# A routed mixture of experts: the fetch of the next tile's weights, who copies the high weights, and where small vectors are loaded

## The edit

Four things change. GpSimd issues the fetch of the low weights of tile i + 2 ahead of the scatter of tile i - 1, and that of tile 0 already near the end of the first mixture. The high weights are copied by ScalarE, in three pieces between its other work. The small vectors are loaded by SyncE at the start of the first mixture. The transposes of the second mixture's weights are spread over the turns, and the last ranking of the first mixture stands one turn earlier, with its scatters. Some buffers share space to make room.

```diff
         load_staged(4)
+        sp.dma_start(small["catb"][:, :], a["itok_B_0_63"].partition_broadcast(NCAT)).then_inc(small["loaded"], 16)
+        sp.dma_start(small["biases"][:, :], a["L1_cond_b"]).then_inc(small["loaded"], 16)
+        ...
         for n in range(NA):
...
-        sp.wait_ge(hi_copied, NTILES)
+        sp.wait_ge(hi_copied, 3 * NTILES)
...
-        def load_weights(i):
-            pool.wait_ge(d_done, (NA + max(i - 2, 0)) * NCH)
+        def load_weights(i, n):
+            pool.wait_ge(d_done, (n + 1) * NCH)
...
             pool.dma_start(wlo[:, slot], low_w[bass.ds(e, 1)].rearrange("o p n -> p (o n)")).then_inc(low_loaded[i % 3], 16)
-            pool.tensor_copy(whi[:, slot], wbig[:, bass.ds(e * WB, WB)]).then_inc(hi_copied, 1)
...
             if n == NA - 1:
                 scatter(LB - 1, 0)
+                scatter(LB - 1, 1)
             accumulate(n)
...
             if n == NA - 3:
                 raise_behind(LB - 1)
-        scatter(LB - 1, 1)
+                for q in range(2):
+                    pool.wait_ge(low_stored[q], 16 * 3 * EB // 2)
+                load_weights(0, NA - 3)
         scatter(LB - 1, 2)
+        scatter(LB - 1, 3)
         raise_behind(LB)
-        scatter(LB - 1, 3)
         for j in range(BPT):
             scatter(LB, j)
-        for q in range(2):
-            pool.wait_ge(low_stored[q], 16 * 3 * EB // 2)
-        for i in range(3):
-            load_weights(i)
+        load_weights(1, NA - 1)
+        load_weights(2, NA - 1)
 
         for i in range(1, NTILES):
+            if i + 2 < NTILES:
+                load_weights(i + 2, NA + i - 1)
             scatter_y(i - 1)
-            if i + 2 < NTILES:
-                load_weights(i + 2)
...
-                if c == 1 and n == NA - 1:
-                    ranks(LB - 1)
...
+            if n == NA - 2:
+                ranks(LB - 1)
...
-            pe.wait_ge(hi_copied, i + 1)
+            pe.wait_ge(hi_copied, 3 * i + 3)
...
+        def high_part(i, k):
+            at, n = ((0, 448), (448, 448), (896, 512))[k]
+            if k == 0:
+                act.wait_ge(d_done, (NA + max(i - 2, 0)) * NCH)
+                if i == EB:
+                    act.wait_ge(table_done, 2)
+                if i >= EB:
+                    chosen_w[i] = act.value_load(table[0:1, 1, i - EB:i - EB + 1], min_val=0, max_val=EB - 1)
+            act.activation(whi[:, i % 3 * WB + at:i % 3 * WB + at + n], wbig[:, bass.ds(chosen_w[i] * WB + at, n)],
+                           ACT.Copy).then_inc(hi_copied, 1)
+
+        for i in range(3):
+            for k in range(3):
+                high_part(i, k)
         round_rows(0)
...
                 rows_silu(i, c)
+                if i and c >= 2 and i + 2 < NTILES:
+                    high_part(i + 2, c - 2)
+                if i > 1 and c == 0 and i + 1 < NTILES:
+                    high_part(i + 1, 2)
                 if c == 1 and i:
                     copy_out(i - 1)
...
-PREP = (9, 11, 13, 14, 15, 16, 17, 27, 29, 31, 32, 33, 34, 35, 45, 47, 49, 50, 51, 52, 53, 63, 64, 65)
+PREP = (13, 15, 17, 21, 23, 25, 27, 29, 31, 33, 35, 39, 41, 43, 45, 47, 49, 51, 53, 57, 59, 61, 63, 65)
...
     @block.sync      # of the inner layers
-        sp.dma_start(catb[:, :], a["itok_B_0_63"].partition_broadcast(NCAT)).then_inc(small_loaded, 16)
-        sp.dma_start(biases[:, :], a["L1_cond_b"]).then_inc(small_loaded, 16)
-        ...
```

More of the change, by code:

```diff
@@ L87, in build_program, with mixtures @@
         layers_loaded = ctx.enter_context(nc.semaphore("layers_loaded"))
+        small = {"loaded": ctx.enter_context(nc.semaphore("small_loaded")), "catb": keep("catb", [NCAT, NB], I32),
+                 "biases": keep("biases", [NCAT, D]), "scale": keep("scale", [P, LAYERS, 2, DH]),
+                 "ln_g": keep("ln_g", [P, LAYERS]), "ln_b": keep("ln_b", [P, LAYERS]), "b2": keep("b2", [P, LAYERS]),
+                 "b1": keep("b1", [P, LAYERS, 2, len(CH)])}
         with ExitStack() as mix:
-            mixtures(nc, a, mix, xT, zT, xh, cst, wbig, idx, ps, y_rows, y_scattered, sel_loaded, layers_loaded)
+            mixtures(nc, a, mix, xT, zT, xh, cst, wbig, idx, ps, y_rows, y_scattered, sel_loaded, layers_loaded,
+                     small)
         with ExitStack() as inner:
-            inner_layers(nc, a, inner, xT, zT, xh, cst, wbig, ps, y_rows, y_scattered, sel_loaded, layers_loaded)
-def mixtures(nc, a, ctx, xT, zT, xh, cst, wbig, idx, ps, y_rows, y_scattered, sel_loaded, layers_loaded):
+            inner_layers(nc, a, inner, xT, zT, xh, cst, wbig, ps, y_rows, y_scattered, sel_loaded, layers_loaded,
+                     small)
+def mixtures(nc, a, ctx, xT, zT, xh, cst, wbig, idx, ps, y_rows, y_scattered, sel_loaded, layers_loaded, small):
     ident = cst[:, C_ID:C_ID + P]
@@ L144, in mixtures @@
     m_buf = sb("m_buf", [P, MR, TILE])
-    gate_p, gate_s = sb("gate_p", [P, NB, EA - 1]), sb("gate_s", [P, NB])
+    gate_p = low[:, 0, 0:NB * (EA - 1)].bitcast(F32).rearrange("p (b e) -> p b e", e=EA - 1)
+    gate_s = sb("gate_s", [P, NB])
     gates = sb("gates", [P, EA, NB])
@@ L159, in mixtures @@
     cnt = sb("cnt", [1, EB])
-    tb = [sb(f"table{k}", [1, EXTRA * EB]) for k in range(2)]
+    tb = [raw[0:1, k, 0:EXTRA * EB] for k in range(2)]
     tiles_of, ends = sb("tiles_of", [1, EB]), sb("ends", [1, EB])
@@ L301, in _, with column @@
         load_staged(4)
+        def column(dst, src):
+            sp.dma_start(dst, src, allow_slow_non_contiguous=True).then_inc(small["loaded"], 16)
+        sp.dma_start(small["catb"][:, :], a["itok_B_0_63"].partition_broadcast(NCAT)).then_inc(small["loaded"], 16)
+        sp.dma_start(small["biases"][:, :], a["L1_cond_b"]).then_inc(small["loaded"], 16)
+        for n, w in enumerate(("L1_ffn_q_scale", "L1_ffn_k_scale")):
+            sp.dma_start(small["scale"][:, :, n, :], a[w].partition_broadcast(P)).then_inc(small["loaded"], 16)
+        column(small["ln_g"][:, :], a["L1_ffn_ln_g"].rearrange("l d -> d l"))
+        column(small["ln_b"][:, :], a["L1_ffn_ln_b"].rearrange("l d -> d l"))
+        column(small["b2"][:, :], a["L1_ffn_b2"].rearrange("l d -> d l"))
+        for n in range(2):
+            for c, cw in enumerate(CH):
+                at = n * HID + c * P
+                column(small["b1"][0:cw, :, n, c], a["L1_ffn_b1"][:, at:at + cw].rearrange("l f -> f l"))
         for n in range(NA):
@@ L723, in copy_out @@
             act.activation(yT, ps[:, O_B[(NA + i) % 2], :], ACT.Copy).then_inc(yT_done, 1)
+        chosen_w = {i: i for i in range(EB)}
+        def high_part(i, k):
[11 more added lines that the diff above has]
+                high_part(i, k)
         round_rows(0)
@@ L867, in make_table @@
             then(dve.tensor_reduce(ends[:, :], grid, AX.X, ALU.add))
-            past = tb[0][:, :].rearrange("p (i e) -> p i e", e=EB)
-            used = tb[1][:, :].rearrange("p (i e) -> p i e", e=EB)
+            past = tb[0].rearrange("p (i e) -> p i e", e=EB)
+            used = tb[1].rearrange("p (i e) -> p i e", e=EB)
             number = cst[0:1, C_TILE:C_TILE + EXTRA]
@@ L921, in _ @@
                 if n == NA - 2:
+                    for k in range(4 * c, min(4 * c + 4, 15)):
+                        choose(LB - 1, k)
+                if n == NA - 1 and c < 2:
                     for k in range(3 * c, 3 * c + 3):
[L923 to L928, removed]
+                        place(LB - 1, k)
+                if n == NA - 1 and c in (1, 2):
+                    for k in range(2 * (c - 1), 2 * (c - 1) + 2):
                         name_rows(LB - 1, k)
-                if n == NA - 1 and c >= 2:
-                    for k in range(3 * (c - 2), 3 * (c - 2) + 3):
-                        place(LB - 1, k)
         remainder(NA - 1, NCH - 1)
@@ L1004, with inner_layers @@
 assert P * FILL * FILLS == SLOTS
-def inner_layers(nc, a, ctx, xT, zT, xh, cst, wbig, ps, y_rows, y_scattered, sel_loaded, layers_loaded):
+def inner_layers(nc, a, ctx, xT, zT, xh, cst, wbig, ps, y_rows, y_scattered, sel_loaded, layers_loaded, small):
     ident = cst[:, C_ID:C_ID + P]
@@ L1015, in sb @@
         return ctx.enter_context(nc.sbuf_tensor(name, shape, dt))
-    small_loaded, const_done, tab_done = sem("small_loaded"), sem("const_done"), sem("tab_done")
+    small_loaded, const_done, tab_done = small["loaded"], sem("const_done"), sem("tab_done")
     onehot_done, bias_ready, bias_done = sem("onehot_done"), sem("bias_ready"), sem("bias_done")
@@ L1042, in inner_layers @@
     out_stored = sem("out_stored")
-    catb, cat_f, onehot = sb("catb", [NCAT, NB], I32), sb("cat_f", [NCAT, NB]), sb("onehot", [NCAT, NB])
-    biases, biasT = sb("biases", [NCAT, D]), sb("biasT", [P, NB])
-    scale = sb("scale", [P, LAYERS, 2, DH])
+    catb, biases, scale, ln_g, ln_b, b2, b1 = (small[k] for k in ("catb", "biases", "scale", "ln_g", "ln_b", "b2", "b1"))
+    cat_f, onehot, biasT = sb("cat_f", [NCAT, NB]), sb("onehot", [NCAT, NB]), sb("biasT", [P, NB])
```

(6 more changed lines are left out.)

## What the kernel has to compute

```python
# layer 0: dense mixture of 8 experts and a shared one, all in float32
g = jnp.einsum('bsd,edf->ebsf', h, Wg); u = jnp.einsum('bsd,edf->ebsf', h, Wu)
expert_outs = jnp.einsum('ebsf,efd->ebsd', jax.nn.silu(g) * u, Wd)
...
# then a mixture that routes each token to 2 of 8 experts, F = 448
probs = jax.nn.softmax(x @ gate_w.T); top_v, top_i = jax.lax.top_k(probs, 2)
...
act = jax.nn.silu(einsum('th,efh->etf', x, w1)) * einsum('th,efh->etf', x, w3)
out = einsum('te,eth->th', rw, einsum('etf,ehf->eth', act, w2))
x = x + out
# layer 1: a matrix and a bias per category, then 2 layers of windowed attention and feed-forward
out = jnp.einsum('bsd,bdh->bsh', x, W[cat_ids]) + b[cat_ids][:, None, :]
...
x = x + _L1_ffn_ref(out, ...)     # x: 32 x 128 x 128
```

## The kernel as it stood

| | |
|---|---|
| median of the runs | 1739.36 us |
| the profiled execution | 1738.4 us, span 1736.7 us |
| TensorE, VectorE, ScalarE, GpSimd busy | 1555.4, 1266.7, 1045.5, 938.5 us |
| busy from 50 to 650 us (first mixture) | TensorE 584.72, ScalarE 330.05 us |
| busy from 650 to 682 us (before the second mixture) | TensorE 4.42, GpSimd 22.51 us |
| busy from 682 to 912 us (second mixture) | TensorE 204.91, VectorE 152.03, ScalarE 128.94, GpSimd 120.58 us |
| busy from 920 to 940 us (start of the inner layers) | TensorE 0.00, GpSimd 5.52 us |
| fetch of low weights, 704 KB | 4.6 us from issue to landing |

### One profiled run, no edit

One profiled execution on the slowest core, in us unless ns is written; L12 is line 12 of the kernel. 1 busy time (PEld: TensorE's weight loads), 2 busy tenths in 40 slices (PEclk: granted clock), 3 DMA queues, 4 the chain that ended last, 5 costly groups with the idle time before them and its releaser, 6 DMA issues. The chain is left out here.

```text
span 1736.7 us, 27263 instructions
## 1 busy us (share of the span) xinstructions
PE 1555.4 (90%) x8216; PEld 1143.2 (66%) x8216; DVE 1266.7 (73%) x1937; ACT 1045.5 (60%) x2539; POOL 938.5 (54%) x565
## 2 busy tenths in 40 slices
PE   7998999999999993888883699999879699999788
PEld 6886788788888873666662367777633377777533
DVE  6775677677777773666662699999753699999643
ACT  4554455555555541555551589989642589989542
POOL 4443357535644634555652588888300788888101
PEclk9999999999999996999996799999999899999999
DMA  6444213211311103344454000000000000000001
GB/s 200 173 169 176 97 43 109 74 60 53 126 54 61 58 15 98 106 149 130 131 170 121 20 25 30 30 36 30 32 0 0 13 31 30 30 36 31 25 7 42
DMA packets 102606, 122.44 MB, mean 71 GB/s; under 512 B 13770, under 2 KB 75700, under 8 KB 101236
## 3 DMA queue, kind: packets, MB, share of 16 engines
q1 hardware_dynamic: 85764, 90.27, 15.8%
q0 software_dynamic: 8304, 26.88, 4.8%
q10 hardware_dynamic: 8448, 4.20, 0.9%
HBM read 69.08 MB, written 35.46 MB: 60 GB/s over the span
## 5 line engine op out<-in xcount | busy, mean ns | idle before, releaser
L463 PE MATMUL ps<-xl,whi 128*128 128x512 f32 x898 | 336.8, 405 | 26.8 <-issue 25.1
L652 ACT ACTIVATE hh<-ps 128x512 fp32r<-128x512 f32 x288 | 172.2, 598 | 266.0 <-DVE ps L746 266.0
L751 DVE TENSOR_TENSOR hl<-ps,hh 128x512 fp32r<-128x512 f32 x288 | 199.1, 691 | 121.3 <-ACT hh L652 116.8
L463 PE MATMUL ps<-xh,whi 128*128 128x512 f32 x576 | 231.7, 402 | 18.1 <-DVE hl L751 15.0
L1169 POOL TENSOR_TENSOR wbig<-wbig 128x1024 f32<-128x1024 f32 x64 | 151.4, 2365 | 172.5 <-DVE wbig L1484 164.6
L463 PE MATMUL ps<-xh,wlo 128*128 128x512 f32 x576 | 226.6, 393 | 0.0
L391 POOL TENSOR_TENSOR zT<-zT,m_buf 128x512 f32<-128x512 f32 x64 | 82.9, 1295 | 255.8 <-DVE m_buf L757 255.4
L746 DVE TENSOR_TENSOR ps<-s_buf,ps 128x512 f32<-128x512 f32 x288 | 199.3, 692 | 22.3 <-PE ps L463 22.0
L463 PEld LDWEIGHTS ps<-xl,whi 128*128 128x128 f32 x898 | 168.5, 193 | 62.3 <-issue 31.8
L1172 POOL TENSOR_TENSOR rr<-ss,minus_half 128x16 f32<-128x16 f32 x64 | 186.2, 2910 | 43.0 <-DVE ss L1510 42.4
L1370 ACT ACTIVATE smp<-smp,nmax 128x128 f32<-128x128 f32 x512 | 198.4, 390 | 2.0 <-DVE nmax L1503 0.6
(11 more groups left out here) (183 smaller groups left out, 3252.3 us busy)
## 6 DMA issues: line engine op xcount, KB each, us to landing
slot_rows<-wbig SPq DMA_DIRECT2D x10, 1690.0 KB, 8.1
vst<-v_all SPq DMA_DIRECT2D x64, 256.0 KB, 2.3
wlo<-low_w POOLq DMA_DIRECT2D x23, 704.0 KB, 4.6
stage<-L_cond_Wg SPq DMA_DIRECT2D x32, 256.0 KB, 2.7
stage<-L_cond_Wu SPq DMA_DIRECT2D x32, 256.0 KB, 3.0
stage<-L_cond_Wd SPq DMA_DIRECT2D x32, 256.0 KB, 4.2
stage<-slot_rows SPq DMA_DIRECT2D x23, 260.0 KB, 3.7
low_w<-low SPq DMA_DIRECT2D x16, 256.0 KB, 4.2
```

Source lines behind the costliest of these rows:

```text
L463: mm = pe.matmul(out, lhs[0:rows, cols], rhs, start=start and k == 0, stop=stop and k == 2)
L652: act.activation(hh[:, c, :], ps[:, U[c % 2], :], ACT.Copy).then_inc(hi_ready, 1)
L751: dve.tensor_tensor(hl[:, c, :], ps[:, U[c % 2], :], hh[:, c, :].bitcast(F32), ALU.subtract).then_inc(lo_ready, 1)
```

## On the chip

Faster: a run takes 2.9% less time than it did.

The changed kernel takes 1690.36 us (median of 4 runs, 1688.43 to 1691.63) against 1740.34 us for the kernel before in the same comparison: a ratio of 0.971, 95% interval 0.9692 to 0.9727. The profiled execution took 1691.63 us, with a span of 1689.9 us.

The account below looks back on a forecast made before the run. The prediction took TensorE as the limit in the second mixture, 204.9 us busy of 230. Its terms, -25 + 5 - 9 - 2 - 1 = -32 us, gave 1707 us, range 1696 to 1722.

Parts of the forecast that it names:

- The small vectors: Between mixture and inner layers: with these vectors there early, sums are paced by the rows, ending near 948 instead of 957.4: -9 us.
- The waits of the second mixture: TensorE's 25.1 us of idling in 11 unnamed waits is late low weights; fetched before the scatters, they all but vanish.
- Their price: Second mixture: ending TensorE's waits by fetching the low weights nearly a tile (8.6 us) sooner was put at -25 us.
- The charge of 5 us for ScalarE's copies: Second mixture: two of three high-weight pieces fit ScalarE's idle gap, the third delays the chain, 0.2 us per tile: +5 us.
- The spread of the transposes: Transposes of the second mixture's weights spread over the turns: should save about 1 us.
- The earlier ranking and scatters: Before the second mixture: doing these earlier should save about 2 us.

## Looking back

### Why the prediction was wrong, and where it held

The main cause of the measured gain is the order on GpSimd, which now issues the fetch of a coming tile's low weights ahead of the four scatters of an older tile's rows: with the fetch put behind the scatters again, and every other change kept, the kernel took 1724.14 us instead of 1690.36, 33.8 us of the 50.0. Done alone in the old kernel, the same order gave 1708.39 us instead of 1739.96.

- **The waits of the second mixture were read rightly.** The forecast said that the 25.1 us of unnamed idle time were late low weights, and that an earlier fetch ends them. They went to zero in the changed kernel, and came back, two of them now put down to that transfer, when the fetch stood behind the scatters again.
- **Their price was too low: -25 us forecast, about -33 measured.** This step failed by counting idle time alone. In the old kernel TensorE's granted clock was 0.50 to 0.53 after four of ten long waits, and such tiles took 12.56 to 12.94 us, where a wait without such a fall made 11.1 to 11.5 us. The ten tiles with waits together took 33.3 us more than ten tiles of 8.55 us; 24.9 us of that were their idle time. The Trainium skill's page "TensorE: Matmul & The Clock Gate" ("Wait — 56ns, not 53.3ns?") has matmuls of 512 columns start 426.7 ns apart at the lower level; the trace agrees, with starts at 711.73 and 712.15 us after one of the waits.
- **The charge of 5 us for ScalarE's copies was wrong; it is about nothing.** The forecast let one of three copies delay the chain. A tile without a wait took 8.55 us with the copies on GpSimd and on ScalarE alike; ScalarE took the work (119.4 to 150.1 us busy over the same 21 tiles) out of its wait for VectorE's product, which fell from 51.1 to 17.7 us. That GpSimd lost the copies brought little: with the order alone changed and the copies still on GpSimd, twenty tiles took 177.6 us against 173.1 in the changed kernel, 3.7 us of it in one tile.
- **The spread of the transposes was put at 1 us; it is worth 17.4 us.** With the old list of turns put back alone the kernel took 1707.78 us. The forecast gave no reason for its 1 us; it looked for TensorE's waits in the second mixture and at the transition, and not at VectorE's in the first: there VectorE stood 19.4 us in six waits for the store of a low part, as pieces in adjacent turns wanted a buffer whose store had not landed. SyncE had issued those stores late, some 15 us after the part in the case of the longest wait, behind loads that waited for GpSimd. The two longest waits, 6.01 and 5.59 us, made turns of 14.9 us, where 8.7 us are usual. The clock is part of the price again: with the old list it was 0.91 from 140 to 180 us, against 1.00 in the changed kernel.
- **A loss of about 11 us was not foreseen.** The new tiles of the small vectors moved the tiles behind them, and TensorE's matmuls in the first mixture ran 2% slower at the same granted clock: turns of 8.35 instead of 8.16 us. With 224 unused bytes behind the small vectors the turns were 8.16 us again, and the kernel took 1679.66 us; 10.7 us less than the changed kernel, or 8.8 us if each is taken against the kernel before of its own comparison. So the first mixture came out only 5.4 us shorter in the trace.
- **The earlier ranking and scatters: -2 us forecast, nothing gained.** The eight scatters of the last batch start 11.28 us after the last weighing in both kernels: with less ahead of them in the changed kernel, GpSimd waits 2.31 us there for VectorE's shares. And the turn with the moved ranking took 10.56 us instead of 8.50; that this loss of 2 us comes from the ranking, which TensorE waits for 1.6 us there, was read from the trace only and not tried alone.
- **The small vectors held: -9 us forecast.** With their loads put back at the start of the inner layers the kernel took 1699.57 us, 9.2 us more. The trace of the change itself shows 7 us; the last sum came 19.8 us after the rows were asked for, and some 18 were forecast. One thing was not: ten requests for rows went out in 8.50 us instead of 16.26, so the late loads had slowed these as well.

The four parts, three put back alone and the loss taken away alone, add up to the 50.0 us measured within a few us: 33.8 + 17.4 + 9.2 - 10.7 = 49.7 us. That they meet so closely is luck, as the turn of the moved ranking, 2 us, is not among them, and the same sum is 52.8 us if each time is taken against the kernel before of its own comparison. The forecast of 1707 us missed since two of its terms were too small by 8 and 16 us and one was needlessly charged with 5, while the loss by placement hid 11 us of that and the ranking brought none of its 2 us.

### What to carry to other kernels

A wait of TensorE is to be priced from one period to the next (here 8.55 against 11.1 to 12.9 us per tile), not by its idle time, as the clock behind it is part of the price; a transfer that other work stands ahead of, in the program of the engine that issues it, is worth moving before that work. When work is regrouped, look for every engine's waits for stores of a small ring of buffers, here two, and for what stands ahead of those stores, not only for waits of the busiest engine. And when a change allocates memory, compare the busy engine's rate in stretches that the change does not touch: 260 instead of 267 matmuls in 60 us showed the hidden loss.

### What the runs showed of the hardware that was not expected

The rate of matmuls at full granted clock depends on where their operands lie. A plain turn of 36 matmuls took 8.16 us (0.227 us each) with the tiles in the old place or 2048 bytes further, 8.35 us (0.232 us each) 1824 bytes further, and 8.29 to 8.40 us 1856 bytes further; in the second mixture a tile took 8.55 us in every placement. The Trainium skill's page "SBUF — State Buffer" ("Who interferes with whom") says that only the port pair shared by VectorE and GpSimd causes contention and that TensorE waits on nobody. By that rule no other engine's access would slow the matmuls; no run here shows whether one does. That placement costs is measured, 10.7 us for 224 unused bytes; the way is open.

A short wait can be followed by the lower clock or not: waits of 2.73, 2.60, 2.69 and 2.15 us were, waits of 2.67, 2.52, 2.47, 2.42, 2.37 and 2.29 us were not. The length of the wait does not tell the two apart in this trace.
